# Last share of the base rows computed tile by tile, with key transposes between its tiles, an early exponential table, and two sums of y on VectorE

### What is the reference?

```python
x = L0_attn_x                                    # (2, 1024, 128)
x = x + 0.5 * ffn(layernorm(x), w1, b1, w2, b2, wr, br)
x = x + attn(layernorm(x), W)
x = x + 0.5 * ffn(layernorm(x), w1, b1, w2, b2, wr, br)

def ffn(x, ...):      # 4 experts, 128 -> 512 -> 128, top 2 of 4 per token
    topk_vals, topk_idx = top_k(x @ wr + br, 2);  gates = softmax(topk_vals)
    h = gelu(einsum('nd,edh->enh', x, w1) + b1);  y = einsum('enh,ehd->end', h, w2) + b2
    c = einsum('eh,ehd->ed', gelu(b1), w2) + b2
    return einsum('nk,nkd->nd', gates, y[topk] - c[topk] + c.sum(axis=0))

def attn(x, W):
    probs = softmax(x @ x.T / sqrt(128))
    vac_sum = where(probs < 0.01, probs, 0).sum(-1)          # W sees only this sum
    sparse = where(probs < 0.01, 0, probs);  sparse /= sparse.sum(-1) + 1e-9
    return sparse @ x + 0.01 * (vac_sum broadcast) @ W.T
```

### What was edited?

- TensorE leaves the loop after unit 29. Share 8 is then computed tile by tile: units 30 and 31 for its first tile, the transposes of key tiles 0 to 3, units 30 and 31 for its second tile. The second tile gets a PSUM bank of its own (bank 3 of h_ps), so VectorE may read the first while the second is written.
- VectorE adds share 7 to the rows of tiles 4 and 5 before the transposed-back sum, takes their statistics, and then handles tiles 6 and 7 one by one, each with its own rstd on GpSimd. Tiles 4 to 7 are normalised after that; before, tiles 4 and 5 were normalised ahead of the rstd of 6 and 7.
- ScalarE runs an Exp on one column right behind the last Gelu, ahead of the first copy of aT.
- The sums of shares 5 and 6 into y_sum go from GpSimd to VectorE, each right behind its gate.

```diff
@@ tensor: rows_ps, shift_rows, rows_down
+            if share == LAST_ROW_SHARE and t == 1:
+                return h_ps[:, END_BANK, 0:P]
             return y_bank(share)[:, t * P:(t + 1) * P]
...
+                if share == LAST_ROW_SHARE:
+                    pe.wait_ge(h_gelu, FFN1_UNITS)
...
+                    if u == END_UNITS[-1] and t < OT - 1:
+                        last.then_inc(end_rows_ps, 1)
@@ tensor: the program
-            for u in range(FFN1_UNITS):
+            for u in range(END_UNITS[0]):
...
-                if u == 30:
-                    back(BACK_BASE, 1)
                 down(u)
 
+            back(BACK_BASE, 1)
+            shift_rows(LAST_ROW_SHARE)
+            pe.wait_ge(h_gelu, FFN1_UNITS)
+            for u in END_UNITS:
+                rows_down(u, range(OT - 1))
             normed_T(0)
+            for u in END_UNITS:
+                rows_down(u, range(OT - 1, OT))
             for c, q in SCORE_ORDER[:OT]:
                 scores(c, q)
             normed_T(1)
@@ scalar
+            def load_exp_table():
+
+                nc.scalar.activation(exp_warm[:], ones[:, 0:1], ACT.Exp)
...
+            load_exp_table()
             aT_copy(0)
@@ gpsimd
-            for a in range(1, 4):
+            for a in range(1, 3):
                 add_share(a)
             rstd(att_norm, 1, *PARTS[0])
-            add_share(4)
-            for c in range(1, NPART):
-                rstd(att_norm, c + 1, *PARTS[c])
+            for c in range(1, len(ATT_NORMS)):
+                rstd(att_norm, c + 1, *ATT_NORMS[c])
@@ vector
+            def add_on_vector(a):
+
+                C = SHARES[ADDS[a]][0]
+                dve.wait_ge(gated, ADDS[a] + 1)
+                dve.wait_ge(y_sum_done, a)
+                ve.tensor_tensor(y_sum[:, C, :], y_sum[:, C, :], y_gated[:, a % 2, :],
+                                 ALU.add).then_inc(y_sum_done, 1)
...
                 if u == 24:
                     gate(5)
+                    add_on_vector(3)
                 if u == 28:
                     norm_var(att_norm, 1, *PARTS[0], PARTS[0][0])
                     gate(6)
+                    add_on_vector(4)
...
+            residual_by_rows(ROW_SHARE)
+            dve.wait_ge(gated, ROW_SHARE + 1)
             residual(*CHUNKS[LAST], BACK_BASE)
-            for half in range(OT):
-                share = ROW_SHARE + half
-                first, n = PARTS[1 + half]
-                residual_by_rows(share)
-                for t in range(n):
-                    if t < n - 1:
-                        dve.wait_ge(tile_added, half * (n - 1) + t + 1)
-                    else:
-                        dve.wait_ge(gated, share + 1)
-                    norm_stats(att_norm, first + t, 1)
-                norm_var(att_norm, 2 + half, *PARTS[1 + half], PARTS[1 + half][0])
-                if half > 0:
-                    normalise(att_norm, aN, 1 + half, *PARTS[half])
-            normalise(att_norm, aN, NPART, *PARTS[END])
+            dve.wait_ge(resid_done, BACK_BASE)
+            norm_stats(att_norm, *PARTS[1])
+            norm_var(att_norm, 2, *PARTS[1], PARTS[1][0])
+            for t in range(OT):
+                c, tile = 2 + t, PARTS[END][0] + t
+                residual_by_rows(LAST_ROW_SHARE, [t])
+                dve.wait_ge(*((tile_added, 2) if t == 0 else (gated, OWN_SHARE)))
+                norm_stats(att_norm, tile, 1)
+                norm_var(att_norm, c + 1, tile, 1, tile)
+            for c in range(1, len(ATT_NORMS)):
+                normalise(att_norm, aN, c + 1, *ATT_NORMS[c])
             W_row_sum_copy()
```

More of the change, by code:

```diff
@@ L67, in build @@
     ROW_SHARE = OWN_SHARE - 2
+    LAST_ROW_SHARE, END_BANK = OWN_SHARE - 1, NBUF - 1
     LAST_SHARE = len(SHARES) - 1
@@ L72, in build @@
     END = NPART - 1
+    ATT_NORMS = [PARTS[0], PARTS[1]] + [(PARTS[END][0] + t, 1) for t in range(OT)]
     OWN_G = OWN_C
@@ L151, in build @@
         warm = sb("warm", [P, GW], F32R)
-        table_warm = sb("table_warm", [P, 1])
+        table_warm, exp_warm = sb("table_warm", [P, 1]), sb("exp_warm", [P, 1])
         xT_hi, xT_lo = sb("xT_hi", [P, N], F32R), sb("xT_lo", [P, N], F32R)
@@ L219, in build @@
         gated, y_sum_done = sem("gated"), sem("y_sum_done")
-        back_ps, resid_done, own_rows_ps, tile_added = (
-            sem(n) for n in ("back_ps", "resid_done", "own_rows_ps", "tile_added"))
+        back_ps, resid_done, own_rows_ps, end_rows_ps, tile_added = (
+            sem(n) for n in ("back_ps", "resid_done", "own_rows_ps", "end_rows_ps", "tile_added"))
         own_up, own_gelu, row_gates_done = sem("own_up"), sem("own_gelu"), sem("row_gates_done")
@@ L263, in build @@
         assert OWN_EARLY >= len(OWN_FIRST)
+        END_UNITS = SHARES[LAST_ROW_SHARE][4]
+        assert END_UNITS == [FFN1_UNITS - 2, FFN1_UNITS - 1]
         FIRST_WITH_PART = {0: 0, LAG - 1: 1, SHARES[2][4][0]: OWN_PART - 1, FFN1_UNITS + OWN_EARLY: len(X_PARTS) - 1}
@@ L407, in shift_rows @@
                 pe.wait_ge(c_step, 3)
+                if share == LAST_ROW_SHARE:
+                    pe.wait_ge(h_gelu, FFN1_UNITS)
                 for t in range(n // P):
                     mm(rows_ps(share, t), y_shift[:, e:e + 1].to_broadcast([P, P]), ident[:],
-                       start=(t == 0 or share == LAST_SHARE), stop=False, is_transpose=True)
+                       start=(t == 0 or share in (LAST_ROW_SHARE, LAST_SHARE)), stop=False, is_transpose=True)
             def rows_down(u, tiles):
@@ L418, in rows_down @@
                                   start=False,
-                                  stop=(k % HT == HT - 1 and (t == n // P - 1 or share == LAST_SHARE)))
+                                  stop=(k % HT == HT - 1 and (t == n // P - 1 or share in (LAST_ROW_SHARE, LAST_SHARE))))
                     if u == len(UNITS) - 1 and t < OT - 1:
                         last.then_inc(own_rows_ps, 1)
+                    if u == END_UNITS[-1] and t < OT - 1:
+                        last.then_inc(end_rows_ps, 1)
                 if OT - 1 in tiles:
@@ L976, in residual, with residual_by_rows @@
                                         scalar=0.25, in1=xt, op0=ALU.mult, op1=ALU.add).then_inc(resid_done, 1)
-            def residual_by_rows(share):
+            def residual_by_rows(share, tiles=range(OT)):
                 C, e, at, n, units = SHARES[share]
@@ L982, in residual_by_rows @@
                     dve.wait_ge(own_rows_ps, 1)
+                elif share == LAST_ROW_SHARE:
+                    dve.wait_ge(end_rows_ps, 1)
                 else:
@@ L985, in residual_by_rows @@
                 dve.wait_ge(row_gates_done, C)
-                if C == LAST:
+                if share == LAST_ROW_SHARE:
                     dve.wait_ge(resid_done, BACK_BASE)
-                for t in range(n // P):
+                for t in tiles:
                     tile = at // P + t
```

### What did one profiled run look like?

How to read it: one execution, slowest core, us unless ns; L and a number is a source line. 1 busy time by engine, 2 the same in 40 slices (tenths; PEclk the granted TensorE clock), 3 DMA queues, 4 the chain that set the end, 5 groups by cost and what they waited for, 6 DMA issues and landing times.

```text
span 92.7 us, 1539 instructions; the slowest of 8 cores (90.8 to 92.7 us)
## 1 busy us (share of the span) xinstructions
PE 85.4 (92%) x497; PEld 71.7 (77%) x497; DVE 62.7 (68%) x207; ACT 56.6 (61%) x122; POOL 22.7 (24%) x34
## 2 busy tenths in 40 slices
PE   3998999959999999999999999979879989999990
PEld 3775898836868788888888989965639969999990
DVE  2465667987989897979886758997189661730241
ACT  0704996564869768686686737029775677875300
POOL 5230441370000097555050406333000220000000
DMA  1989920000850003910000000000000000000001
GB/s 53 219 195 280 318 102 0 0 5 12 209 244 0 0 11 53 336 64 0 0 0 7 0 0 0 0 0 4 0 0 7 0 0 0 0 0 7 0 0 57
DMA packets 2863, 5.05 MB, mean 55 GB/s; under 512 B 680, under 2 KB 1576, under 8 KB 2600
## 3 DMA queue, kind: packets, MB, share of 16 engines
q1 hardware_dynamic: 2136, 4.56, 16.3%
q10 hardware_dynamic: 720, 0.41, 1.9%
HBM read 4.80 MB, written 0.16 MB: 54 GB/s over the span
## 4 chain that ended last, share of the span: by engine, by line
PE 82%; DMA 7%; ACT 3%; issue 2%; DVE 2%; ACTq 1%; DVEq 0%
PE y_ps L417 12%; PE h_ps L382 9%; PE h_ps L385 9%; PE h_ps L379 9%; DMA w_raw<-data 7%; PE y_ps L454 6%; PE y_ps L451 6%; PE y_ps L456 6%; PE y_ps L455 6%; PE h_ps L399 3%; PE h_ps L531 3%; PE y_ps L548 2%; PE prep_ps L548 2%; PE h_ps L538 2%; ACT expS L694 2%
## 5 line engine op out<-in xcount | busy, mean ns | idle before, releaser
L954 DVE TENSOR_TENSOR h_lo<-h_ps,h_hi 128x512 fp32r<-128x512 f32 x22 | 15.1, 687 | 3.4 <-ACT h_ps L643 2.9
L639 ACT ACTIVATE h_hi<-h_ps,b_col 128x512 fp32r<-128x512 f32 x17 | 11.7, 689 | 8.1 <-PE h_ps L385 8.1
L379 PE MATMUL h_ps<-xT_hi,w_hi 128*128 128x512 f32 (+1 forms) x40 | 15.5, 386 | 0.4 <-ACT w_hi L624 0.4
L643 ACT ACTIVATE h_full<-h_ps,b_col 128x256 f32<-128x256 f32 (+1 forms) x28 | 12.2, 493 | 5.2 <-PE h_ps L385 5.2
L643 ACT ACTIVATE h_ps<-h_ps,b_col 128x512 f32<-128x512 f32 x22 | 14.4, 656 | 0.9 <-PE h_ps L385 0.9
L382 PE MATMUL h_ps<-xT_hi,w_lo 128*128 128x512 f32 (+1 forms) x40 | 14.1, 353 | 0.1
L385 PE MATMUL h_ps<-xT_lo,w_hi 128*128 128x512 f32 (+1 forms) x40 | 14.1, 353 | 0.0
L417 PE MATMUL y_ps<-w_raw,h_full 128*128 128x128 f32 x96 | 12.2, 275 | 0.0
L417 PEld LDWEIGHTS y_ps<-w_raw,h_full 128*128 128x128 f32 x96 | 11.4, 192 | 0.0
L454 PE MATMUL y_ps<-h_hi,w_lo 128*128 128x512 f32 x22 | 9.0, 410 | 1.0 <-issue 1.0
L379 PEld LDWEIGHTS h_ps<-xT_hi,w_hi 128*128 128x128 f32 x40 | 7.5, 188 | 2.6 <-ACT w_hi L624 0.6
(11 more groups left out here) (144 smaller groups left out, 159.1 us busy)
## 6 DMA issues: line engine op xcount, KB each, us to landing
gate_all<-gate_dram SPq DMA_DIRECT2D x2, 1024.0 KB, 6.1
w_raw<-data SPq DMA_DIRECT2D x7, 256.0 KB, 8.2
X<-data SPq DMA_DIRECT2D x2, 128.0 KB, 3.1
w_raw<-data ACTq DMA_DIRECT2D x2, 128.0 KB, 4.8
X<-data SPq DMA_DIRECT2D x1, 256.0 KB, 8.4
const_in<-data ACTq DMA_DIRECT2D x1, 70.0 KB, 8.3
y<-X ACTq DMA_DIRECT2D x1, 64.0 KB, 1.6
y<-X SPq DMA_DIRECT2D x1, 64.0 KB, 1.5
```

Of the source, the lines that this page charges most:

```text
L379: mm(ps, hi, hi_x, start=True, stop=False)
L639: nc.scalar.activation(h_hi[:, b, cols], h_ps[:, b, cols], ACT.Gelu, bias=b1_col[:, k:k + 1])
L643: last = nc.scalar.activation(full[:, b, cols], h_ps[:, b, cols], ACT.Gelu, bias=b1_col[:, k:k + 1])
L954: ve.tensor_tensor(h_lo[:, b, :], h_ps[:, b, :], h_hi[:, b, :], ALU.subtract).then_inc(h_lo_done, 1)
```

### How fast was the old version?

| | before |
|---|---|
| median of 3 runs (lowest, highest) | 93.78 us (93.64, 104.19) |
| the profiled execution's own time | 94.46 us |
| its span, slowest core (all 8) | 92.7 us (90.8 to 92.7) |
| TensorE busy | 85.4 us, 92% of the span |
| VectorE busy | 62.7 us, 68% |
| ScalarE busy | 56.6 us, 61% |
| GpSimd busy | 22.7 us, 24% |
| chain of waits, share by engine | TensorE 82%, DMA 7%, ScalarE 3% |
| VectorE TENSOR_TENSOR on 128x512, mean of one | 687 ns |
| GpSimd TENSOR_TENSOR of y_sum, 128x512, mean of one | 1290 ns |
| granted TensorE clock, all cores | 1.000 |

### Faster or slower?

Faster: a run takes 0.72% less time than it did.

| | before | after |
|---|---|---|
| median of 22 runs each | 94.17 us | 93.45 us |
| lowest run | 93.61 us | 92.62 us |
| ratio after to before, with its 95% interval | | 0.9928 [0.9907, 0.9949] |
| the profiled execution's own time | 94.46 us | 93.13 us |
| its span, slowest core (all 8) | 92.7 us (90.8 to 92.7) | 91.3 us (90.3 to 91.3) |

The change makes the kernel 0.7% faster, about 0.68 us of 94 (0.48 to 0.87 us by the interval).

The account below looks back on a forecast made before the run. TensorE was taken to bound the kernel up to the scores, then VectorE as the new limit; short scores about 0.5 us earlier shift everything behind: 93.78 - 0.5 = 93.3 us, range 92.8 to 93.9.

Parts of the forecast that it names:

- The key copy leaves TensorE's path: Before the long scores: ScalarE's 0.61 us copy and hand-overs lie under share 8's second tile; scores start about 0.65 us earlier.
- The early exponential table buys almost nothing: ScalarE before the exponentials: the table load ends at 63.84, the first long score of two near 63.6, so almost no gain.
- The slow aN come from GpSimd's sum: VectorE, tiles 0 to 3: without GpSimd's 1.26 us sum four aN take 1.2 us, not 2.05, giving 0.85 back.
- the forecast's other side: Slow first aN unrelated to GpSimd's sum: VectorE's last aN ends near 65.7, TensorE waits, time about 94.0 us.
- VectorE becomes the limit: In the stretch of the scores: VectorE is the new limit, its last aN near 64.85, 0.3 us later than before.
- The small steps of tiles 6 and 7 one by one: VectorE before the last aN: handling tiles 6 and 7 separately costs about 0.6 us in dependent small steps.
- Everything behind shifts with them: After the copy of keys 4 and 5: short scores start about 0.5 us earlier, and everything behind moves with them.

### Why was the prediction right, and where it was not?

The forecast was 93.3 us, 0.5 us faster, within 92.8 to 93.9; the measured median is 93.45 us and the gain 0.68 us (0.48 to 0.87). Time and direction came out. The sum did not come about as written: one step overrated what the stretch of the scores would give, and two gains that were not in the sum, 0.24 and 0.22 us, made up for it. That the total came out near the forecast is in good part luck.

**The main cause.** The gain has three parts, and none is large. "The stretch" is the time from TensorE's transposes of the second y sum to its transposes of the kept weights; it holds the scores and their exponentials.

The first part is the order by tiles. With it alone (both sums on GpSimd, no early table) the ratio to before was 0.9952 [0.9915, 0.9989] (the third part is in it, too), and the stretch fell from 9.31 to 9.16 us, as against 9.14 with the whole change. The second is the sum of share 5 on VectorE. TensorE no longer waits for GpSimd's 1.29 us sum before it transposes the first y sum, and the piece around these transposes fell from 2.01 to 1.76 us. With the two sums moved alone it fell to 1.76 as well, and with the order by tiles alone or the early table alone it stayed at 2.03.

The third was meant by no part of the change. TensorE's matmuls in the 17 units ahead of these transposes follow each other a little faster, 24.50 us in place of 24.72. The same 24.50 is found with the early table alone and with the order by tiles alone, and 24.72 with the sums alone. With the 0.07 us of smaller differences the three make 0.70 us, against 0.68 measured. The first two are shown by their experiments; the third is located, and what brings it is open.

**The key copy leaves TensorE's path, 0.65 us: right in mechanism, under-sized.** The forecast had the long scores, of the keys of tiles 0 to 3, start 0.65 us earlier. They started 0.85 us earlier against the start of the stretch (2.88 us behind it, not 3.73). The forecast counted ScalarE's 0.61 us copy and its hand-overs from the modelled end of the transposes; with no wait left, the first score also starts while the last matmul of the rows is still in flight (60.62 against an end near 60.79).

**The early exponential table buys almost nothing: right for the load.** With it alone the stretch stayed 9.31 us: the 1.28 us load was covered by the first long score, and the second exponential waited for its own score. The kernel with it was even so 0.30 us shorter in the mean over its cores' spans (its ratio, 0.9975 [0.9939, 1.0011], can't tell), of which 0.22 us is the third part above and lies ahead of the load.

**The slow aN come from GpSimd's sum, 0.85 us back: right.** The aN are VectorE's normalised rows, one instruction of 128x128 for each tile. Without a sum beside them the four aN of tiles 0 to 3 took 1.11 us (1.2 was forecast) in place of 2.05. With a useless GpSimd sum put back beside them in the kernel after, they took 2.09 us and the stretch grew by 0.70 us, and the ratio to before rose from 0.9928 to 1.0013, at 94.07 us. This is about the price of the forecast's other side, 94.0 us. In the kernel as it stands the relief bought 0.02 us of the stretch (9.16 to 9.14), since the idle told of below took the rest. The Trainium skill, page "SBUF — State Buffer", section "Who interferes with whom", states that VectorE and GpSimd share a pair of SBUF ports, that `tensor_scalar` can take it, and that whichever issues first holds it "for the whole instruction". The trace agrees for the first aN, 1.325 us long beside the 1.59 us sum. The section also states that a VectorE instruction with at most one SBUF input, outside its two-port modes, does not contend with GpSimd. The trace agrees: in the kernel before, VectorE's tensor_tensor h_lo at 52.03, with one input in PSUM and one in SBUF, ran beside a GpSimd sum from 52.19 and took 0.68 us, as the mean of its kind (0.69).

**VectorE becomes the limit, its last aN 0.3 us later: right in kind, off in size.** It ended 0.47 us later (6.16 us behind the start of the stretch, not 5.69). The small steps of tiles 6 and 7 one by one, from the add to X of tile 6 to the last variance, cost 0.74 us more than before, where 0.6 was forecast. On top of them VectorE stood idle for 0.39 us before its add to tile 7, though nothing that it needed was late. The forecast had no term for this idle. With 22 memsets of an unused column put ahead of VectorE's work, which move all its later instructions by 22 places, the idle was gone, and the last aN ended at 5.80, only 0.11 us later than before.

**"Everything behind shifts with them": this step failed.** The forecast let the short scores start 0.5 us earlier and moved everything behind by as much. The first short exponential did start 0.42 us earlier (7.08 us behind the start of the stretch, not 7.50). The second started only 0.17 us earlier (7.76, not 7.93), since it needs the keys of tiles 6 and 7, and so the last aN, which was late. The threshold needs both, so 0.17 us is what the rest of the kernel got. Of the 0.5 us, 0.37 went to the idle: with the 22 memsets added to the kernel after the stretch fell to 8.77 us, 0.54 less than before, and the kernel took 92.71 us, ratio 0.9897 [0.9853, 0.9941].

**The sum of share 5 was left out of the forecast.** In the kernel before, TensorE's weight load waited 0.23 us for GpSimd's sum, and the forecast gave this wait no term. It is worth 0.24 us, more than the 0.17 us that the stretch gave.

### What carries over to other kernels?

When work leaves the path of one engine, follow every part of what comes next, not only the first: a join (here a threshold over all keys) moves with its latest input. Look for short idle pieces under "issue" on the engine that has become the limit; if one keeps its length in all cores and no semaphore arrives at its end, shift that engine's instructions by a few cheap ones where it waits anyway, and see whether the idle moves. A GpSimd sum that overlaps SBUF work of VectorE costs twice: its own length before whoever waits for it, and VectorE's next instruction.

When the parts of a gain do not add up to it, compare stretches that the change does not touch, too: a third of this gain lay there. And where each run lists all cores, the mean of their spans can show 0.2 us that the time of the slowest core hides.

### What did the runs show of the hardware?

VectorE's idle goes with a place in its instruction stream. In the kernel after, and with the extra GpSimd sum, it stood before the add of tile 7 (0.39 us); with 6 memsets it stood before the add of tile 6 (0.31 us). Each time this was the 188th instruction record of VectorE, and the record in front of it was a wait of VectorE's queue. With 22 memsets the 188th record is VectorE's sum of share 6. A queue wait stands in front of it too, but the 0.75 us gate ahead was still being worked off, and there is no idle. With the order by tiles alone it is the first of the last four aN, with a small step of 0.15 us and no wait in front, and there is no idle either.

In the kernel after, and with 6 memsets, the DMA records have an 8 KB packet of the kind "instruction" on queue 14, on every core 0.6 to 0.7 us behind the start of that 188th record. With 22 memsets it comes 0.3 to 0.6 us behind the start of the sum of share 6, while that runs. So the packet moves with the record, but it starts after the idle is over and can't be what VectorE waited for. That the cause is the fetching of instructions is argued from this coincidence; that the idle sits at the place in the stream is shown by the two kernels with memsets. The Trainium skill, page "Runtime: NRT & Kernel Launch", section "Instruction fetch mechanics", states that an engine's sequencer fetches its instructions in blocks over a DMA queue of its own, and that crossing a block is mostly hidden. If this idle is such a crossing, it was hidden with 22 memsets and cost 0.37 us of the stretch in the kernel after.

TensorE's pace in the first layer differed by 1.2% at a granted clock of 0.998 to 1.000, and it seems to go with the kernel. The same 17 units, in one profile of each kernel, on all cores within 0.04 us:

| kernel | 17 units | mean core span, runs | to before |
|---|---|---|---|
| before | 24.72 us | 91.42 us, 34 (a second chip: 91.42, 16) | |
| sums alone | 24.72 | 91.22, 11 | -0.21 |
| early table alone | 24.50 | 91.12, 10 | -0.30 |
| order by tiles alone | 24.50 | 90.97, 10 | -0.45 |
| after with a GpSimd sum | 24.50 | 91.48, 12 | +0.06 |
| after with 22 memsets | 24.59 | 90.37, 6 | -1.05 |
| after with 6 memsets | 24.80 | 91.03, 10 | -0.39 |

In each of these kernels, the differences to before that its one profile shows from the start of the 17 units to the end of the span add up to the last column within 0.08 us (for instance -0.27 with the early table, -0.44 with the order by tiles, -1.00 with 22 memsets). Without the 17 units the early table would be off by 0.25 us and the order by tiles by 0.23. This speaks against an accident of the profiled execution. For the kernel after (24.50 us) the mean core span is 90.85 us over 20 runs; the spans of before beside them are not on record.

What sets the pace is open. The four kernels with 24.50 us all hold the one-column tile made for the early table, whether or not ScalarE runs the Exp, and the two with 24.72 do not; the kernel with the extra GpSimd sum holds a further tile of 512 columns, the memset kernels one of 22 or 6. The place of the tiles in SBUF is therefore a candidate, but no run varied it alone. A difference of spans between two single profiles, here 92.7 and 91.3 us, is no measure of a change of this size; the stretches read from marks close by are.
